# Opening and ending of a two-layer graph kernel rewritten: alpha's weights transposed by the caller, pair 1's t done early, last output projection in two parts

## The edit

wq and wk of layer 0 are handed over transposed, so the 32 transposes and their copies are gone. Both come in four pieces, and M's four rows are accumulated side by side in four banks, piece by piece. The input tile has two slots, so pair 1's x is loaded in the opening; its layer norm, transposes and t are done there, and step 0 no longer has them. hw of pair 1 stands earlier in step 0. The weights are staged in other tiles and split at other places. The last pair's o is made in two parts, the first ahead of the last half of probs times v, and each graph is stored by itself.

```diff
@@ SyncE
+            for c in range(C):
+                if c == 2:
+                    sp.dma_start(x_in_sb[:, 0], x_pairs[0]).then_inc(x_in, 16)
+                sp.dma_start(wq0T_sb[:, c], wq0T[c * P:(c + 1) * P]).then_inc(w0_in[c], 16)
+                sp.dma_start(wk0T_sb[:, c], wk0T[c * P:(c + 1) * P]).then_inc(w0_in[c], 16)
+            sp.dma_start(adj_sb[:], adj_pairs[0]).then_inc(adj_in, 16)
+            load_weight(W0, w0)
+            load_weight(WQ, wq1)
...
+            sp.dma_start(x_in_sb[:, 1], x_pairs[1]).then_inc(x_in, 16)
             load_adj(1)
-            load_x(1)
+            sp.wait_ge(m_done, C)
+            load_weight(WK, wk1)
+            load_weight(WV, wv1)
+            sp.wait_ge(split_done, WK + 1)
+            load_weight(WO, wo1)
...
-            store(pairs - 1, (pairs - 1) % 2)
-            sp.wait_ge(stored, 16 * pairs)
+            for b in range(PAIR):
+                sp.wait_ge(y_ready, 2 * (pairs - 1) + b + 1)
+                sp.dma_start(out_pairs[pairs - 1][:, b], xs[:, (pairs - 1) % 2, b]).then_inc(stored, 16)
+            sp.wait_ge(stored, 16 * (pairs + 1))
@@ ScalarE, step
                 copy_probsT(g, 4)
+                if not more:
+                    att_hi(g, 0)
                 copy_probsT(g, 5)
@@ VectorE, opening
-            norm0_stats(0)
+            norm0_stats(0, 0)
+            norm_apply(0, 0, x_in_sb[:, 0], xn0)
             masks(0, 0)
...
+            split_lo_weight(W0)
             split_h0(0)
...
+            for r in range(C):
+                m_row(r)
+            norm0_stats(1, 1)
+            norm_apply(0, 1, x_in_sb[:, 1], xn0)
+            split_lo_weight(WQ)
             mask_alpha(0)
+            split_lo_weight(WK)
             alpha_sums(0)
+
+            dve.wait_ge(hw_done, 2)
+            split_h0(1)
             residual0(0, 0, 0)
...
             lo_h1(0, 0)
             lo_h1(0, 1)
...
+            split_lo_weight(WV)
+            split_lo_weight(WO)
@@ TensorE
+            def project_last_o(g, b, half):
+
+                wait(pe, score_masked, g, UNITS, UNITS)
+                wait(pe, att_split, g, 2, half + 1)
+                last = by_rows(banks[:, last_o_bank[b]], attT_hi, attT_lo, b, o_hi, o_lo, 2 * half, 2 * half + 2)
+                if half == 1:
+                    last.then_inc(o_done, 1)
+
+            for c in range(C):
+                if c == C - 1:
+                    pe.wait_ge(ident_ready, 1)
+                    transpose_x0(0, True)
+
+                pe.wait_ge(w0_in[c], 16 * 2)
+                for r in range(C):
+                    last = nc.tensor.matmul(banks[:, m_bank[r]], wq0T_sb[:, c, chunk(r)], wk0T_sb[:, c],
                                             start=(c == 0), stop=(c == C - 1))
...
+            project_t(0, 0, True)
+            project_t(0, 1, True)
             alpha_product(0)
+
+            transpose_x0(1, True)
+            pe.wait_ge(split_done, W0 + 1)
             project_hw(0, 0)
             project_hw(0, 1)
             alpha_hw(0, 0)
             alpha_hw(0, 1)
+            project_t(1, 0, True)
             transpose_x1(0)
+            project_t(1, 1, True)
+            pe.wait_ge(split_done, WK + 1)
+            for c in range(3):
+                if c == 2:
+
+                    pe.wait_ge(tT_ready, 4)
                 project_q(0, c)
                 project_k(0, c)
...
             over_pairs(pe, step)
+            project_last_o(pairs - 1, 0, 0)
+            project_last_o(pairs - 1, 1, 0)
             probs_v(pairs - 1, 1)
-            project_o(pairs - 1, 0, False)
-            project_o(pairs - 1, 1, False)
+            project_last_o(pairs - 1, 0, 1)
+            project_last_o(pairs - 1, 1, 1)
```

More of the change, by code:

```diff
@@ L24, with graph_layers_kernel @@
 BIG = 1e38
-def graph_layers_kernel(nc, x, adj, w0, wq0, wk0, wq1, bq1, wk1, bk1, wv1, bv1, wo1, bo1, out):
+def graph_layers_kernel(nc, x, adj, w0, wq0T, wk0T, wq1, bq1, wk1, bk1, wv1, bv1, wo1, bo1, out):
     graphs = x.shape[0]
@@ L56, in graph_layers_kernel @@
         ident = sb("ident", [P, P])
-        x_in_sb = sb("x_in_sb", [P, PAIR, D])
+        x_in_sb = sb("x_in_sb", [P, 2, PAIR, D])
         xs = sb("xs", [P, 2, PAIR, D])
@@ L114, in graph_layers_kernel @@
         edge_bank, alpha_bank = 4, 6
-        m_bank = [0, 3]
-        wraw_in = [sem(f"wraw_in{i}") for i in range(7)]
+        m_bank = [0, 3, 4, 5]
+        last_o_bank = [1, 2]
+        w0_in = [sem(f"w0_in{c}") for c in range(C)]
+        wraw_in = [sem(f"wraw_in{i}") for i in range(5)]
         bias_in = sem("bias_in")
@@ L121, in graph_layers_kernel @@
         ident_ready = sem("ident_ready")
-        wT_done = sem("wT_done")
-        wT_ready = sem("wT_ready")
         m_done = sem("m_done")
@@ L188, in wait @@
                 eng.wait_ge(semaphore, value)
[L191 to L197, removed]
+        wq0T_sb = probs[:].rearrange("p s h k -> p s (h k)")
+        wk0T_sb = probsT[:].rearrange("p s h k -> p s (h k)")
+        stage = [wq0T_sb, wk0T_sb, xs[:].rearrange("p a b d -> p (a b) d")]
+        split_into = [(w_hi, w_lo), (q_hi, q_lo), (k_hi, k_lo), (v_hi, v_lo), (o_hi, o_lo)]
+        W0, WQ, WK, WV, WO = range(5)
+        staged = [[stage[2]], [xn1[:], v[:]], [stage[0]], [stage[1]], [stage[0]]]
         def over_pairs(eng, step):
@@ L212, in _, with load_weight @@
         def _(sp):
[L213 to L221, removed]
+            def load_weight(i, w):
+                rows = w.rearrange("(c p) o -> p c o", p=P)
+                if len(staged[i]) == 1:
+                    sp.dma_start(staged[i][0], rows).then_inc(wraw_in[i], 16)
+                else:
+                    sp.dma_start(staged[i][0], rows[:, 0:2]).then_inc(wraw_in[i], 16)
+                    sp.dma_start(staged[i][1], rows[:, 2:4]).then_inc(wraw_in[i], 16)
+            for c in range(C):
[6 more added lines that the diff above has]
+            load_weight(WQ, wq1)
             def load_adj(n):
@@ L226, in load_adj, with load_x @@
                 sp.dma_start(adj_sb[:], adj_pairs[n]).then_inc(adj_in, 16)
-            def load_x(n):
+            def load_x(n, parity):
                 wait(sp, x1_ready, n, 2, 0)
                 sp.wait_ge(x_in, 16)
-                sp.dma_start(x_in_sb[:], x_pairs[n]).then_inc(x_in, 16)
+                sp.dma_start(x_in_sb[:, parity], x_pairs[n]).then_inc(x_in, 16)
             def store(g, parity):
@@ L236, in store @@
                 sp.dma_start(out_pairs[g], xs[:, parity]).then_inc(stored, 16)
+            sp.wait_ge(x_in, 16)
+            sp.dma_start(x_in_sb[:, 1], x_pairs[1]).then_inc(x_in, 16)
             load_adj(1)
-            load_x(1)
+            sp.wait_ge(m_done, C)
[3 more added lines that the diff above has]
+            load_weight(WO, wo1)
             def step(g, parity, prev, more, more2):
@@ L246, in step @@
                 if more2:
-                    load_x(g + 2)
+                    load_x(g + 2, parity)
             over_pairs(sp, step)
-            store(pairs - 1, (pairs - 1) % 2)
-            sp.wait_ge(stored, 16 * pairs)
+            for b in range(PAIR):
+                sp.wait_ge(y_ready, 2 * (pairs - 1) + b + 1)
+                sp.dma_start(out_pairs[pairs - 1][:, b], xs[:, (pairs - 1) % 2, b]).then_inc(stored, 16)
+            sp.wait_ge(stored, 16 * (pairs + 1))
         @block.gpsimd
@@ L274, in _ @@
             inverse_root(0, 0)
+            inverse_root(1, 0)
             inverse_root(0, 1)
-            inverse_root(1, 0)
             pool.wait_ge(bias_in, 16 * 4)
@@ L298, in _ @@
             act.dma_start(bo[:], bo1.rearrange("(a d) -> a d", a=1).to_broadcast([P, D])).then_inc(bias_in, 16)
-            for i in range(2 * C):
-                act.wait_ge(wT_done, i + 1)
-                nc.scalar.activation(wT[i // C][i % C], banks[:, x0_bank[i % 2]], ACT.Copy).then_inc(wT_ready, 1)
             def split_hi_weight(i):
-                act.wait_ge(wraw_in[i], 16)
-                nc.scalar.activation(split_into[i][0][:], stage[i % 2], ACT.Copy).then_inc(split_hi, 1)
+                act.wait_ge(wraw_in[i], 16 * len(staged[i]))
+                for k, raw in enumerate(staged[i]):
+                    part = C // len(staged[i])
+                    last = nc.scalar.activation(split_into[i][0][:, k * part:(k + 1) * part], raw, ACT.Copy)
+                last.then_inc(split_hi, 1)
             def m_row(r):
                 act.wait_ge(m_done, r + 1)
-                nc.scalar.activation(m_hi[:, r], banks[:, m_bank[r % 2]], ACT.Copy).then_inc(m_hi_ready, 1)
+                nc.scalar.activation(m_hi[:, r], banks[:, m_bank[r]], ACT.Copy).then_inc(m_hi_ready, 1)
             def relu_h0(n):
@@ L377, in att_hi @@
                 last.then_inc(att_hi_ready, 1)
[L379 to L382, removed]
+            split_hi_weight(W0)
             relu_h0(0)
[L384 to L388, removed]
+            for r in range(C):
+                m_row(r)
+            split_hi_weight(WQ)
             copy_t(0, 0)
```

(136 more changed lines are left out.)

## What the kernel has to compute

```python
# x: 64 x 128 x 512 f32, adj: 64 x 128 x 128 int32, all weights 512 x 512
h = relu(layernorm(x))
alpha = relu((h @ wq) @ (h @ wk).T) * (adj != 0)
x = x + softmax(alpha, axis=1) @ (h @ w)                 # layer 0
h = relu(layernorm(x))
q, k, v = h @ Wq + bq, h @ Wk + bk, h @ Wv + bv          # layer 1, 16 heads of 32
s = where(adj == 0, -inf, q_head @ k_head.T / sqrt(32))
x = x + concat(softmax(s) @ v_head) @ Wo + bo
```

## Baseline

| | |
|---|---|
| median of three runs | 1571.99 us |
| the profiled execution: time, span | 1572.15 us, 1570.4 us |
| PE busy | 1547.0 us (99%) |
| DVE busy | 1088.6 us (69%) |
| ACT busy | 905.7 us (58%) |
| chain that ended last, by engine | PE 98%, DMA 1%, DVE 1% |
| first weight (1 MB), issue to landing | 6.0 us |
| store of a pair (512 KB), issue to landing | 2.8 us (median) |

### One profiled run, no edit

How to read it: one execution, slowest core, us unless ns; L and a number is a source line. 1 busy time by engine, 2 the same in 40 slices (tenths; PEclk the granted TensorE clock), 3 DMA queues, 4 the chain that set the end, 5 groups by cost and what they waited for, 6 DMA issues and landing times.

```text
span 1570.4 us, 35339 instructions
## 1 busy us (share of the span) xinstructions
PE 1547.0 (99%) x13312; PEld 1361.9 (87%) x13312; DVE 1088.6 (69%) x2185; ACT 905.7 (58%) x3154; POOL 120.7 (8%) x103
## 2 busy tenths in 40 slices
PE   7899999999999999999999999999999999999998
PEld 4788889888889888899888899888898888898886
DVE  5577766767767667767777667777667677677665
ACT  5365556556556556556556556556555566565565
POOL 0000000000000000000000000000000000000000
PEclk9999999999999999999999999999999999999999
DMA  6000000000000000000000000000000000000000
GB/s 214 18 15 31 32 30 17 17 27 30 30 17 17 30 27 30 30 17 17 30 27 30 30 17 17 27 30 30 30 17 17 27 30 30 18 17 29 28 15 28
DMA packets 31565, 45.77 MB, mean 29 GB/s; under 512 B 3248, under 2 KB 11440, under 8 KB 31536
## 3 DMA queue, kind: packets, MB, share of 16 engines
q1 hardware_dynamic: 29808, 45.10, 8.1%
q10 hardware_dynamic: 1728, 0.27, 0.1%
HBM read 28.58 MB, written 16.78 MB: 29 GB/s over the span
## 4 chain that ended last, share of the span: by engine, by line
PE 98%; DMA 1%; DVE 1%; ACT 0%; issue 0%; POOL 0%; ACTq 0%; DVEq 0%
PE banks L691 12%; PE banks L693 12%; PE banks L692 12%; PE banks L680 11%; PE banks L681 11%; PE banks L679 11%; PE banks L838 8%; PE banks L810 4%; PE banks L849 4%; PE banks L735 4%; PE banks L703 4%; PE banks L756 3%; PE banks L882 0%; PE banks L742 0%; PE banks L872 0%; DMA probs<-in_L_gnn_wq 0%
## 5 line engine op out<-in xcount | busy, mean ns | idle before, releaser
L359 ACT ACTIVATE probs<-probs,nmax 128x128 f32<-128x128 f32 x1024 | 396.4, 393 | 0.6 <-DVE nmax L546 0.6
L540 DVE SCALAR_TENSOR_TENSOR probs<-banks,mask_add 128x512 f32<-128x512 f32 x256 | 170.1, 685 | 91.5 <-PE banks L838 56.0
L359 ACT ACTIVATION_READ_ACCUMULATOR probs<-probs,nmax 128x1 f32 x1024 | 196.6, 192 | 0.0
L368 ACT ACTIVATE probsT<-banks 128x512 f32<-128x512 f32 x256 | 144.7, 592 | 86.8 <-PE banks L838 84.8
L554 DVE TENSOR_TENSOR probs<-probs,rsums 128x512 f32<-128x512 f32 x256 | 179.2, 700 | 8.7
L546 DVE TENSOR_REDUCE nmax<-probs 128x4 f32<-128x512 f32 x256 | 170.8, 677 | 0.0
L350 ACT ACTIVATE qT<-banks,bq 128x256 f32<-128x256 f32 x128 | 60.6, 474 | 177.0 <-PE banks L693 177.0
L838 PE MATMUL banks<-ident,probs 128*128 128x128 f32 x1024 | 151.9, 276 | 0.3 <-DVE probs L554 0.3
L264 POOL TENSOR_TENSOR rstd<-var_eps,minus_half 128x2 f32<-128x2 f32 x64 | 44.4, 694 | 1398.5 <-DVE var_eps L461 1398.5
L691 PE MATMUL banks<-hT_hi,wq_hi 128*128 128x256 f32 x512 | 150.4, 294 | 1.3 <-DVE hT_lo L528 1.3
L691 PE MATMUL banks<-hT_hi,m_hi 128*128 128x256 f32 x512 | 146.6, 286 | 1.4 <-DVE m_lo L582 1.4
(11 more groups left out here) (100 smaller groups left out, 3816.4 us busy)
## 6 DMA issues: line engine op xcount, KB each, us to landing
x_in_sb<-in_x SPq DMA_DIRECT2D x32, 512.0 KB, 3.2
out_x<-xs SPq DMA_DIRECT2D x32, 512.0 KB, 2.8
adj_sb<-in_adj SPq DMA_DIRECT2D x32, 128.0 KB, 2.1
probs<-in_L_gnn_wq SPq DMA_DIRECT2D x1, 1024.0 KB, 6.0
probsT<-in_L_gnn_wk SPq DMA_DIRECT2D x1, 1024.0 KB, 8.5
probs<-in_L_gnn_weight SPq DMA_DIRECT2D x1, 1024.0 KB, 5.2
probsT<-in_L_gnn_Wq SPq DMA_DIRECT2D x1, 1024.0 KB, 5.4
probs<-in_L_gnn_Wk SPq DMA_DIRECT2D x1, 1024.0 KB, 5.0
```

The source lines that it names most:

```text
L359: last = nc.scalar.activation(probs[:, s, j], probs[:, s, j], ACT.Exp, bias=nmax[:, s, j:j + 1], accum_out=sums[:, s, j:j + 1])
L368: nc.scalar.activation(probsT[:, u % SLOTS].rearrange("p h q -> p (h q)"), banks[:, tr_bank[u]], ACT.Copy).then_inc(probsT_ready, 1)
L540: nc.vector.scalar_tensor_tensor(probs[:, s], banks[:, 0:HC, i * P:(i + 1) * P], SCALE, mask_b, ALU.mult, ALU.add).then_inc(score_masked, 1)
```

## A guess before measuring

TensorE, busy for 99% of the span, was taken to set the pace. Opening terms 10.8 - 1.4 + 5.7 + 2.8 = 17.9 us, less 1.5 for waits, plus about 3 from the ending, gave 1552.5 us, range 1547.5 to 1559.

## Timing with the edit

Run time went up by 4.4%.

The changed kernel takes 1642.81 us (median of four, 1637.98 to 1645.17) against 1572.11 us: slower, ratio 1.0445, 95% interval 1.0424 to 1.0466. The forecast was 1552.5 us.

What follows compares the result with a forecast made beforehand.

Steps and rivals of the forecast that it cites:

- the first one: Whole kernel: TensorE, busy for 99% of the span, sets the pace; only the opening and the ending can give time.
- the opening: Start to step 0: layer norm 1 10.8 us earlier, q delayed 1.4, step 0 5.7 shorter, clock 2.8; 17.9 us before allowance.
- the ending: After the loop: part of the last o moved earlier and a smaller last store, gaining about 3 us.
- step 0: First step: 5.7 us shorter, since the t of pair 1 is done in the opening.
- The way to slower that was named: Opening and step 0: TensorE at half clock through 30 us of matmuls, weight splits delaying step 0; near 1576 us, chance 0.02.
- the allowance for step 0: Step 0: 1.5 us taken off the 17.9 us for waits, its softmax having less work beside it.
- M was to end near 19.5 us: Opening: M's products start at about 4.2 us and need 14.3, transposes about 1; M ends 11.8 us earlier.
- Layer norm 1: Opening: begins 10.8 us ahead of 48.10, about 1 us lost because VectorE first splits pair 1's h.
- the t of pair 1 in the gap: Opening: costs some 6.0 us, half inside the wait from 48.10 to 55.24, delaying q by about 1.4 us.
- the clock kept at 1.00: Opening: with the gap filled the clock, 0.69 there before, holds; about 2.8 us on first products of q and k.
- Half of the last o: Ending: 2.8 us moves into the wait before the last probs times v, delaying that by about 2 us.
- The remaining half: Ending: what is left of the last o shrinks from 7.5 us to about 3.

## Review

### Why the prediction was wrong

The forecast was 1552.5 us with 0.95 for faster; the changed kernel took 1642.81 us against 1572.11 us.

**What decided it: the loop's place in the program.** The step that failed is the first one, that only the opening and the ending can change the time. The sum had terms for the opening, step 0 and the ending, and put the steady loop, whose code the change hardly touches, at nothing without a reason: it was to keep its 47.50 us per step. It didn't. The new opening is 62 TensorE instructions shorter, so the loop's 1731 instructions (two steps) moved and lay across eight instruction blocks of 256 instead of seven. At each of the 13 jumps back TensorE then waited for its own instructions, once for 1.4 to 2.0 us and once for 2.0 to 2.4 us, and ran on for a while at 1.2 GHz (granted clock 0.50 to 0.52 from 195 to 198 us, behind the jump looked at): 6.7 us per jump, 87.2 us in all. With the changed kernel otherwise as it is and only the loop placed at the 16th instruction of a block, the kernel took 1559.38 us and the instruction packets fell from 137 to 20; with the old kernel and only its loop moved to the 215th, it took 1661.43 us. With the changed kernel's loop at the 58th it took 1556.51 us, and at the 66th, eight instructions on, 1605.61 us: the limit for this loop lies where it passes from seven blocks to eight.

By the Trainium skill (Runtime: NRT & Kernel Launch, section Instruction fetch mechanics) instructions are refilled in 16 KiB blocks of 256. The trace agrees, with 137 packets for 2.24 MB, 16.4 KB each. By the same section of the Trainium skill a taken branch whose target isn't in the current window of two pages has to wait until the target is fetched. The wait is in the trace, about 2 us behind a jump; a window of two pages is not what the runs show, since a loop over seven blocks jumped back without a stall (47.50 us per step), and the measurement decides.

With the loop's loss away, at the 16th or the 58th instruction, the changed kernel took 12.7 and 13.2 us less than the kernel before. That is still 4 to 7 us above the forecast, from the opening and the ending.

**The way to slower that was named was another.** It had TensorE at half clock through the opening and the weight splits holding up step 0, near 1576 us. In the changed kernel neither happened: the opening gave 13.7 us, and the slowdown lay in thirteen steps that the change doesn't edit. A small piece of it showed with the loop at the 16th instruction of a block: there TensorE waited 1.9 us for M's split, which came late behind the split of a weight on VectorE, and ran at a granted clock of 0.50 from 26 to 28 us, and the opening gave 11.4 us only.

**The opening: right in kind, too large in size.** Forecast: 16.4 us after the allowance for step 0; measured: 13.7 us in the changed kernel. M was to end near 19.5 us and ended at 22.66. The first pieces landed at 4.92 us instead of 4.2, and the products were slower than the price from the old trace: TensorE's timeline of the changed kernel has 24 instructions of M at 0.56 us each, then eight at 0.45.

```profile
4.92 13.43 PE L909 MATMUL banks<-probsT,probs 128*128 128x512 f32 x24 [4.92 <-DMA probsT<-in_L_gnn_wk]
18.19 1.04 PE L724 MATMUL banks<-ident,xn 128*128 128x128 f32 x8
19.06 3.60 PE L909 MATMUL banks<-probsT,probs 128*128 128x512 f32 x8
```

At 0.45 us the 24 would have taken 10.8 us. Of the 3.2 us that M ended late, 1.2 us came back without a term in the sum: t waited 0.2 us for M's split behind the last product, where it had waited 1.4 us. So t began 9.8 us earlier, at 22.86 us. Layer norm 1 began 7.3 us earlier, not 10.8: between the two 2.5 us were lost and not 1, since TensorE's transposes of pair 1 (0.87 us) stand there too and the t of pair 0 took 0.6 us longer. From there on the terms held. Up to the first scores, with the t of pair 1 in the gap and the clock kept at 1.00 from 50 to 60 us, 1.4 us more were to be gained, and it was 2.2 us; from there to the sum of the output bias, with a shorter step 0 and its waits, 4.2 us, and it was 4.3.

**The ending: 3 us forecast, 0.7 us measured.** Half of the last o moved ahead of the last probs times v as forecast, but delayed it by 2.9 us instead of 2: it began 7.4 us after the last product of v, where it had been 4.5 us. The remaining half took 4.6 us, not 3, because most of its products ran 0.43 us apart instead of 0.23, at 1.2 GHz (granted clock 0.53 from 1637 to 1639 us), behind the wait for the split; the old o took 7.4 us. The old o had the same slow stretch in its first products, and the half kept the whole of it. That is nothing won, and the smaller last store, 2.4 us instead of 3.2 from the last sum to the end, is about all that is left.

### What to carry to other kernels

A loop on an engine has a place in the instruction stream, and code ahead of it shifts that place: before pricing a change to an opening, count the compiled loop body of the busiest engine in blocks, and fix the head's place if the body is near the limit. When a steady step that nobody edited gets longer once per jump, look at the count of instruction packets and at "issue" waits behind the jump before looking at data. Price an opening from products at the rate they have there, not from the middle of the trace.

### What the runs showed of the hardware that was not expected

- TensorE's loop of 1731 instructions was kept from one pass to the next where it spanned seven blocks of 256 (20 packets in the whole execution) and fetched anew where it spanned eight (137 packets, nine per jump). Where only its last five instructions lay in the eighth block, it was fetched at nine of thirteen jumps (101 packets). That it was kept at all, so that a jump cost nothing visible (47.50 us per step), was not expected either.
- The cost of a jump depends on how much of the first block is left: with 33 or 41 instructions two stalls, 6.7 and 7.2 us; with 145 or 176 one stall, 2.5 to 2.8 us in all (1589.82 and 1592.93 us against some 1557, over 13 jumps).
- The stalls cost more than their own length: a step with 3.6 us of idle time had 2.1 us of extra busy time too, at the lower clock.
- M's first products began 0.85 us apart up to 10.2 us and 0.43 us apart later, while the granted clock reads 1.00 in both stretches. The ratio is that of the two clock levels; what it was has not been tried.
